# Group sums of a GroupNorm by block transposes on VectorE in place of small TensorE matmuls, with ScalarE's copies in another order

## The diff under test

The block matrix `group_avg`, its two TensorE matmuls for the mean and the one for the variance go, and so does their PSUM tile. VectorE makes the group sums itself: it transposes the 32x32 blocks of a 128x32 tile whose columns hold the channel sums, adds eights along the free axis, spreads each sum over eight columns with the scale, and transposes back. In ScalarE's order, `copy_first(u, A, 1)` goes ahead of `minus_high(u, E5)`, and `keep_inner(u, 1)` ahead of `minus_high(u + 1, B)`.

```diff
--- before.py
+++ after.py
@@ -61,10 +61,14 @@
         extra = sb("extra", [P, 2, NPIX], f32)
         sumdiff = sb("sumdiff", [P, CH, TILES, 2, W], f32)
         ident = sb("ident", [P, P], f32)
-        group_avg = sb("group_avg", [P, P], f32)
         zrow = sb("zrow", [P, CH, W], f32)
-        sums = sb("sums", [P, 2, CH], f32)
-        squares = sb("squares", [P, CH], f32)
+
+        sums = sb("sums", [P, 32], f32)
+        squares = sb("squares", [P, 32], f32)
+        turned = sb("turned", [P, 32], f32)
+        octet = sb("octet", [P, 32 // GROUP], f32)
+        spread = sb("spread", [P, 32], f32)
+        total = sb("total", [P, 32], f32)
         negmean = sb("negmean", [P, CH], f32)
         gn = sb("gn", [P, 4, CH], f32)
         gain = sb("gain", [P, CH], f32)
@@ -88,7 +92,6 @@
         tmix = wbuf[:, 0:4 * TAP].rearrange("p (l k n) -> p l k n", l=2, k=2)
 
         prod = ctx.enter_context(nc.psum_tensor("prod", [P, 6, NPIX], f32))
-        stat = ctx.enter_context(nc.psum_tensor("stat", [P, 512], f32))
 
         w_loaded = [sem(f"w_loaded{c}") for c in range(CH)]
         x_loaded = [[sem(f"x_loaded{h}{c}") for c in range(CH)] for h in range(2)]
@@ -106,10 +109,9 @@
         u_ready = sem("u_ready")
         table_ready = sem("table_ready")
         sums_ready = sem("sums_ready")
-        mean_ready = sem("mean_ready")
+        stat_step = sem("stat_step")
         negmean_ready = sem("negmean_ready")
         squares_ready = sem("squares_ready")
-        var_ready = sem("var_ready")
         variance_ready = sem("variance_ready")
         root_ready = sem("root_ready")
         gn_step = sem("gn_step")
@@ -194,23 +196,15 @@
         @block.gpsimd
         def _(pool):
             pool.memset(ident[:, :], 0.0).then_inc(const_step, 1)
-            pool.memset(group_avg[:, :], 1.0 / (GROUP * H * W)).then_inc(const_step, 1)
             pool.memset(zrow[:, :, :], 0.0)
             edges = diff[:, :, :, :, :].rearrange("p c t r w -> p (c t r) w")
             pool.memset(edges[:, :, 0:1], 0.0)
             pool.memset(edges[:, :, W + 1:W + 2], 0.0)
-            pool.wait_ge(const_step, 2)
+            pool.memset(sums[:, :], 0.0)
+            pool.memset(squares[:, :], 0.0)
+            pool.wait_ge(const_step, 1)
             pool.affine_select(out=ident[:, :], in_=ident[:, :], compare_op=ALU.not_equal, fill=1.0,
-                               base=0, pattern=[[-1, P]], channel_multiplier=1).then_inc(const_step, 1)
-
-            groups = group_avg[:, :].rearrange("p (g m) -> p g m", m=GROUP)
-            pool.affine_select(out=groups, in_=groups, compare_op=ALU.is_ge, fill=0.0, base=0,
-                               pattern=[[-GROUP, P // GROUP], [0, GROUP]],
-                               channel_multiplier=1).then_inc(const_step, 1)
-            pool.wait_ge(const_step, 4)
-            pool.affine_select(out=groups, in_=groups, compare_op=ALU.is_ge, fill=0.0, base=GROUP - 1,
-                               pattern=[[GROUP, P // GROUP], [0, GROUP]],
-                               channel_multiplier=-1).then_inc(const_ready, 1)
+                               base=0, pattern=[[-1, P]], channel_multiplier=1).then_inc(const_ready, 1)
 
 
             for n in range(1, 8 * IMAGES):
@@ -226,7 +220,7 @@
                          (sums_ready, 4 * i + 2 * h + c), (x_done, ends))
                 nc.scalar.activation(extra[:, :, :].rearrange("p j n -> p (j n)").bitcast(f16),
                                      xbuf[:, par, h, c, :], ACT.Copy,
-                                     accum_out=sums[:, h, c:c + 1]).then_inc(sums_ready, 1)
+                                     accum_out=sums[:, CH * h + c:CH * h + c + 1]).then_inc(sums_ready, 1)
 
             def square_up(i, par, c):
 
@@ -303,8 +297,8 @@
                 high(u, E0)
                 if h == 0 and stats:
                     add_up(i + 1, 1 - par, 0, 1, 2 * u)
+                copy_first(u, A, 1)
                 minus_high(u, E5)
-                copy_first(u, A, 1)
                 if h == 1 and stats:
                     norm_edges(i + 1, 0)
                     norm_rows(i + 1, 1 - par, 0, 0)
@@ -321,10 +315,9 @@
                     add_up(i + 1, 1 - par, 1, 1, 2 * u)
                 copy_first(u, B, 1)
                 keep_inner(u, 0)
+                keep_inner(u, 1, 4 * (i + 2) if h == 0 and stats else 0)
                 if ahead:
                     minus_high(u + 1, B)
-                keep_inner(u, 1, 4 * (i + 2) if h == 0 and stats else 0)
-                if ahead:
                     high(u + 1, B)
                 if h == 0 and stats:
                     square_up(i + 1, 1 - par, 0)
@@ -438,30 +431,15 @@
                         ins = end_terms(l, c, 1, 1, False, True)
                         ins.then_inc(end_done, 1)
 
-            def group_mean(i):
-                wait_all(pe, (sums_ready, 4 * (i + 1)), (gain_ready, i))
-                nc.tensor.matmul(stat[:, 0:CH], group_avg[:, :], sums[:, 0, :], start=True, stop=False)
-                nc.tensor.matmul(stat[:, 0:CH], group_avg[:, :], sums[:, 1, :], start=False,
-                                 stop=True).then_inc(mean_ready, 1)
-
-            def group_var(i):
-                pe.wait_ge(squares_ready, CH * (i + 1))
-                nc.tensor.matmul(stat[:, CH:2 * CH], group_avg[:, :], squares[:, :], start=True,
-                                 stop=True).then_inc(var_ready, 1)
-
             def unit(i, h, last=False, first=False):
                 u = 2 * i + h
                 first_unit = first and h == 0
                 stats = not last
                 pair(u, A, 0, first_unit)
-                if h == 1 and stats:
-                    group_var(i + 1)
                 pair(u, A, 1)
                 pair(u, B, 0, first_unit)
                 pair(u, B, 1)
                 inner(u, first_unit)
-                if h == 0 and stats:
-                    group_mean(i + 1)
                 outer(u)
 
             def image(i, last=False, first=False):
@@ -480,8 +458,6 @@
                         ins = nc.tensor.transpose(
                             prod[:, tap % 6, ci * C + c * P:ci * C + c * P + P], src, ident[:, :])
                 ins.then_inc(w_turned, 1)
-            group_mean(0)
-            group_var(0)
             pe.wait_ge(wt_ready, 9)
             image(0, first=True)
             with pe.Fori(1, LAST) as i:
@@ -490,16 +466,32 @@
 
         @block.vector
         def _(dve):
+            def group_total(source, n, scale):
+
+                nc.vector.transpose(turned[:, :], source).then_inc(stat_step, 1)
+                dve.wait_ge(stat_step, n + 1)
+                nc.vector.tensor_reduce(octet[:, :], turned[:, :].rearrange("p (g m) -> p g m", m=GROUP), AX.X,
+                                        ALU.add).then_inc(stat_step, 1)
+                dve.wait_ge(stat_step, n + 2)
+                nc.vector.tensor_scalar(spread[:, :].rearrange("p (g m) -> p g m", m=GROUP),
+                                        octet[:, :].unsqueeze(2).broadcast_to([P, 32 // GROUP, GROUP]),
+                                        scale / (GROUP * H * W), None, ALU.mult).then_inc(stat_step, 1)
+                dve.wait_ge(stat_step, n + 3)
+                nc.vector.transpose(total[:, :], spread[:, :]).then_inc(stat_step, 1)
+                dve.wait_ge(stat_step, n + 4)
+
             def centre(i):
-                dve.wait_ge(mean_ready, i + 1)
-                nc.vector.tensor_scalar(negmean[:, :], stat[:, 0:CH], -1.0, None,
-                                        ALU.mult).then_inc(negmean_ready, 1)
+                dve.wait_ge(sums_ready, 4 * (i + 1))
+                group_total(sums[:, :], 8 * i, -1.0)
+                nc.vector.tensor_tensor(negmean[:, :], total[:, 0:CH], total[:, CH:2 * CH],
+                                        ALU.add).then_inc(negmean_ready, 1)
 
             GN_STEPS = 4
 
             def variance(i):
-                wait_all(dve, (var_ready, i + 1), (norm_ready, 2 * CH * i))
-                nc.vector.tensor_scalar(gn[:, 0, :], stat[:, CH:2 * CH], GN_EPS, None,
+                wait_all(dve, (squares_ready, CH * (i + 1)), (norm_ready, 2 * CH * i))
+                group_total(squares[:, :], 8 * i + 4, 1.0)
+                nc.vector.tensor_scalar(gn[:, 0, :], total[:, 0:CH], GN_EPS, None,
                                         ALU.add).then_inc(variance_ready, 1)
 
             def make_gain(i):
```

## The computation

```python
def reference(x, weight):            # x (32, 256, 64, 64) f32, weight (256, 256, 3, 3) f32
    g = x.reshape(32, 32, 8, 64, 64)
    m = jnp.mean(g, axis=(2, 3, 4), keepdims=True)
    s = jnp.var(g, axis=(2, 3, 4), keepdims=True)
    v = ((g - m) / jnp.sqrt(s + 1e-5)).reshape(x.shape)
    x_hat = jnp.fft.rfftn(v, s=(65, 65), axes=(-2, -1))
    w_hat = jnp.fft.rfftn(weight[:, :, ::-1, ::-1], s=(65, 65), axes=(-2, -1))
    res = jnp.einsum('bihw,oihw->bohw', x_hat, w_hat)
    return x + jnp.fft.irfftn(res, s=(65, 65), axes=(-2, -1))[:, :, 1:, 1:]
```

## Where the time went without the edit

| | us |
|---|---|
| time, median of 3 runs | 2752.03 |
| the profiled execution | 2751.51 |
| its span | 2749.8 |
| PE busy (matmuls) | 2692.4 (98%), 15588 instructions |
| DVE busy | 2505.4 (91%), 2348 instructions |
| ACT busy | 2123.5 (77%), 1867 instructions |
| chain that ended last | PE 96%, DVE 2%, ACT 1%, issue 1% |

### One profiled run, no edit

One profiled execution on the slowest core, in us unless ns is written; L12 is line 12 of the kernel. 1 busy time (PEld: TensorE's weight loads), 2 busy tenths in 40 slices (PEclk: granted clock), 3 DMA queues, 4 the chain that ended last, 5 costly groups with the idle time before them and its releaser, 6 DMA issues.

```text
span 2749.8 us, 40857 instructions
## 1 busy us (share of the span) xinstructions
PE 2692.4 (98%) x15588; PEld 1530.7 (56%) x15588; DVE 2505.4 (91%) x2348; ACT 2123.5 (77%) x1867; POOL 218.9 (8%) x267
## 2 busy tenths in 40 slices
PE   4899999999999999999999999999999999999998
PEld 2455555555555555555555555555555555555555
DVE  7999999999999999999999999999999999999997
ACT  6777787877877877877777878778777778787773
POOL 0000000000000000000000000000000000000000
PEclk8999999999999999999999999999999999999999
DMA  3675665766756656656657667566567566576653
GB/s 134 139 174 117 168 165 120 173 151 132 175 135 147 172 122 158 170 118 168 165 120 173 148 134 175 135 147 171 121 159 172 117 168 164 121 174 149 133 115 92
DMA packets 73894, 404.80 MB, mean 147 GB/s; under 512 B 8208, under 2 KB 8208, under 8 KB 40848
## 3 DMA queue, kind: packets, MB, share of 16 engines
q0 software_dynamic: 36720, 133.71, 36.4%
q1 hardware_dynamic: 37152, 270.81, 26.2%
HBM read 136.58 MB, written 134.22 MB: 98 GB/s over the span
## 4 chain that ended last, share of the span: by engine, by line
PE 96%; DVE 2%; ACT 1%; issue 1%; DMA 0%; DVEq 0%; SPq 0%; ACTq 0%
PE prod L401 71%; PE prod L414 24%; DVE diff L554 0%; ACT xn L250 0%; ACT xn L234 0%; DMA item<-in_L_conv_weight_dram 0%; PE stat L444 0%; ACT v_hi L271 0%; PE prod L480 0%; PE stat L449 0%; DVE item L541 0%; DVE ue_lo L673 0%; PE stat L443 0%; DVE wmax L653 0%; DVE item L545 0%
## 5 line engine op out<-in xcount | busy, mean ns | idle before, releaser
L401 PE MATMUL prod<-v_hi,u_hi 128*128 128x504 f16 (+1 forms) x3072 | 1167.1, 380 | 17.1 <-DVE v_lo L701 16.7
L401 PE MATMUL prod<-v_lo,u_hi 128*128 128x504 f16 (+1 forms) x3072 | 1167.1, 380 | 0.0
L401 PE MATMUL prod<-v_hi,u_lo 128*128 128x504 f16 (+1 forms) x3072 | 1167.1, 380 | 0.0
L267 ACT ACTIVATE v_lo<-item 128x2048 f16<-128x2048 f32 x255 | 487.3, 1911 | 393.2 <-DVE item L548 276.3
L414 PE MATMUL prod<-v_hi,ue_hi 128*128 128x256 f16 x2048 | 559.6, 273 | 8.8 <-DVE sumdiff L587 3.9
L414 PE MATMUL prod<-v_hi,ue_lo 128*128 128x256 f16 x2048 | 559.7, 273 | 0.0
L414 PE MATMUL prod<-v_lo,ue_hi 128*128 128x256 f16 x2048 | 559.6, 273 | 0.0
L401 PEld LDWEIGHTS prod<-v_hi,u_hi 128*128 128x128 f16 x3072 | 303.4, 99 | 370.6 <-issue 17.6
L401 PEld LDWEIGHTS prod<-v_hi,u_lo 128*128 128x128 f16 x3072 | 300.8, 98 | 363.8 <-issue 1.1
L401 PEld LDWEIGHTS prod<-v_lo,u_hi 128*128 128x128 f16 x3072 | 300.8, 98 | 353.0 <-issue 0.8
L271 ACT ACTIVATE v_hi<-item 128x2048 f16<-128x2048 f32 x256 | 487.1, 1903 | 1.1 <-DVE item L548 1.1
(11 more groups left out here) (98 smaller groups left out, 2317.9 us busy)
## 6 DMA issues: line engine op xcount, KB each, us to landing
xbuf<-in_x_dram SPq DMA_DIRECT2D x128, 1024.0 KB, 6.9
out_dram<-xbuf SPq DMA_DIRECT2D x128, 1024.0 KB, 4.0
v_lo<-item POOLq DMA_DIRECT2D x255, 512.0 KB, 5.8
xbuf<-in_L_conv_weight_dram SPq DMA_DIRECT2D x1, 1152.0 KB, 5.0
item<-in_L_conv_weight_dram SPq DMA_DIRECT2D x1, 1152.0 KB, 7.3
```

What stands on the lines that cost most here:

```text
L267: nc.scalar.activation(v_lo[:, k, :], item[:, k % 2, :], ACT.Copy, scale=-1.0).then_inc(nhi_ready, 1)
L401: ins = nc.tensor.matmul(bank[:, :, o0:o1], w[:, 2 * k + b, col:col + P], v[:, ci, :, b, o0 + kw - 1:o1 + kw - 1], start=(n == 0), stop=(n ...
```

## Timing with the edit

The kernel needs nearly the same time, 0.23% less.

| | before | after |
|---|---|---|
| time, median of 12 runs each, us | 2751.97 | 2745.53 |
| span of the profiled execution, us | 2749.8 | 2744.1 |
| PE busy, us | 2692.4 | 2678.2 |
| DVE busy, us | 2505.4 | 2555.2 |
| ACT busy, us | 2123.5 | 2123.1 |

The ratio is 0.9977, with a 95% interval of 0.9968 to 0.9985: 6.4 us faster, a little under half of the 13 us that were forecast.

A forecast was written before the change was run, and what follows sets the result against it. The prediction took TensorE to bound the kernel where the change acts: 2752.0 - 14.3 (group sums removed) + 1.6 (start) = 2739.3 us, stated as 2739 us, range 2734 to 2747 us.

The forecast's parts named there:

- The small matmuls are on the path and go: Group sums between TensorE's matmuls, 0.46 us per image in the chain of waits; removing them in 31 images saves 14.3 us.
- The start costs 1.6 us: First image's mean and variance precede the first matmul; eight VectorE steps of 0.20 us cost about 1.6 us once.
- VectorE's added 1.6 us per image is off the path: Eight more VectorE operations, 50 us in all, should hide in 1.68 us idle before the second unit's second gather.
- ScalarE's moved copies: Banks and first sums slightly earlier, coarse copies 1 to 2 us later; needed many us afterwards, so nothing counted.
- The stated way to the other side: VectorE's slack used up, late reads and coarse copies hold TensorE 1.6 us per image: 2790 us; chance of slower 0.07.

## Looking back

### Why the prediction was half right

**Main cause.** Taking the group sums off TensorE wins 0.50 us in each image, about 15 us in all: with ScalarE's new order in both, an image takes 83.70 us with the sums on TensorE and 83.20 us with them on VectorE. Stalls for code on VectorE hold TensorE back in 14 images and give 9.5 us of it back. The new order wins 1.6 us in the first image and the start costs 1.5 us, so the traces leave 5.6 us, and 6.4 us were measured between the medians (2751.97 to 2745.53 us). With VectorE's loop moved by 64 instructions and nothing else that repeats changed, the stalls vanished and the kernel took 2736.7 us; moved by 128 instructions they returned, and it took 2745.83 us.

**The small matmuls are on the path and go.** Right. The prediction had 14.3 us, from 0.46 us per image in the chain of waits; where no stall stood in the way the period of an image fell by 0.50 us. The sum was low by under 1 us in this term.

**The start costs 1.6 us.** Right in size: the first matmul of the convolution started at 50.58 us instead of 49.12 us, 1.46 us later.

**VectorE's added 1.6 us per image is off the path.** Right for the changed kernel, but not for the reason given, and the size was short. The argument was a slack of 1.68 us ahead of the second gather in an image's second unit, and nothing was counted for ScalarE's moved copies. The work measures 1.9 us of VectorE's time per image, not 1.6 us, because its steps stand 0.22 to 0.25 us apart and not 0.20 us. That is more than the slack, of which 0.07 us was left, and a further wait of 0.5 us in the first unit went too. What kept it off TensorE was the order of ScalarE's copies. With the group sums on VectorE, ScalarE's old order and no code stalls the kernel took 2775.8 us, slower than before: a copy that frees a bank for TensorE waited behind the coarse copy of an item that VectorE made late, and every image took 84.41 us instead of 83.20 us. With the new order it took 2736.7 us. On the kernel before, where VectorE is earlier, the new order alone gave 2751.0 us, no difference outside the uncertainty; its trace has 1.8 us won in the first image and none in the others. So the order is worth next to nothing by itself and 39 us once VectorE has the sums. The slack at one wait did not show this: a late item had a second way to TensorE, through ScalarE's queue.

**The sum had no term for code.** This is the step that failed, and the reason why the time lies above the 2739 us of the sum 2752.0 - 14.3 + 1.6. The sum put VectorE's eight added steps at nothing outside the start and did not ask what a longer loop does. VectorE's loop grew from 252 to 284 instructions per pass. In 14 of 15 passes it then stood 3.46 us on average at the loop's head, 48.4 us in all, with five fetches of 8192 bytes per pass where there had been ten in the whole run. The term that was missing is what reaches TensorE: 0.65 us of each stall, 1.03 us in one, 9.5 us in all. With the loop moved by 64 instructions and the stalls gone the kernel took 2736.7 us, 2.6 us below the 2739.3 us of the sum. How much of a stall reaches TensorE also hangs on ScalarE's order. In the new order VectorE's wait ahead of the second gather in the first unit falls from 2.73 to 1.30 us in a stalled pass and takes up 1.4 us; the rest that does not reach TensorE was not traced. In the old order that wait is 3.1 us with and without a stall, TensorE lost the full 3.4 us each time, and the kernel took 2823.44 us.

**The stated way to the other side**, in which VectorE's late work holds TensorE for 1.6 us per image and the kernel takes 2790 us, did not come about, but it was a real danger. With the sums on VectorE, the old order and no stalls it is what happens, at 1.21 us per image and 2775.8 us.

What stays open: how much code is held at once. The runs show that the loop's place decides and that moves of 64 and 128 instructions have opposite outcomes. Other distances were not tried.

### What to carry to other kernels

When a change adds instructions to a loop, look in the profile after for idle time put down to "issue" on the first operation of the loop body and for more packets on the code queue; if both are there, move the loop's start by some cheap instructions placed in an idle stretch ahead of it, which here brought 8.8 us. When work moves to another engine, follow each of its later results through the queues of the engines that use it, not only to the wait that shows slack: copies that free a bank or feed the bounding engine belong ahead of those whose input comes late. Time the parts of a two-part change apart, since here one part was worth next to nothing alone and the other was a loss alone (2823.44 us), while together they gained.

### What the hardware showed unexpectedly

- A loop of 284 instructions on VectorE either keeps its code or pays 3.46 us on average at each jump back, depending on where it begins: 11 packets of code in the whole run at one place, 80 or 81 at two others that lie 128 instructions apart.
- The stall comes at every jump back to the head of the loop, and not when the loop is first entered: 15 passes, 14 jumps back, 14 stalls.
- With 64 one-column memsets in VectorE's wait for the weights the first matmul started 0.7 us later (50.58 to 51.28 us), and with 128 of them as much (51.26 us). The memsets themselves were over at 3.1 and 4.9 us, before the first weights were there at 5.95 and 6.04 us. What came later was the second half of the weights, whose maximum VectorE began at 9.54 and 9.62 us instead of 8.79 us; why is open.
- A 32x32 block transpose of a 128x32 f32 tile took 0.20 to 0.21 us on VectorE, and a group sum with the operation that uses it, five dependent steps, lengthened VectorE's work by 0.93 and 0.96 us. The TensorE matmuls with two columns that the two group sums of an image replaced took 0.50 us of TensorE per image.
